# Retention and experts on one core: rotated sums and the gate product on VectorE, squares on ScalarE

## The chip, the cores and the metric

One core of one Trainium2 chip. The time is that of one launch in device microseconds, as the median of several runs. TensorE (PE) multiplies matrices; VectorE (DVE), ScalarE (ACT) and GpSimd (POOL) do the rest; SyncE (SP) issues most of the transfers. Each engine takes its instructions in the order in which they were written, and they wait for each other through semaphores.

## The reference

Eight sequences of 512 rows and 128 columns, float32, pass a retention block and a layer of eight experts. What the change touches is in the first:

```python
q = x @ q_w + q_b; k = (x @ k_w + k_b) * SCALING; v = x @ v_w + v_b; g = x @ g_w + g_b
qr = q * cos + rotate_every_two(q) * sin        # theta shift, the same for k
qk = einsum('bhmd,bhnd->bhmn', qr, kr) * mask   # 16 heads, decaying causal mask
qk = qk / clip(abs(qk.sum(-1)), 1.0, None)
out = einsum('bhmn,bhnd->bhmd', qk, v)          # 16 columns per head
out = (out - mean) / sqrt(var + 1e-05)          # per row and head
out = silu(g) * out
attn = out @ o_w + o_b
...
x = x + ga * attn                               # then: layernorm, top 2 of 8 experts, weighted sum, residual
```

## The kernel before

The kernel walks over the eight sequences (batches i = 0 to 7). Each is cut into four tiles of 128 rows (t = 0 to 3). `attention_and_tiles(i, b)` is written out once for each engine; b is the batch before, whose tail (last tile, second norm, routing) lies at the start of batch i. Between the pieces of attention stand `tile_steps(i, place)`: steps of the experts' work on 99 tiles of 128 routed rows, spread by hand over 18 places of batches 2 to 7; what is left of them runs in `last_tail` after batch 7. `keep_busy` fills places without steps with matmuls whose result nobody reads.

Per batch, TensorE projects q, the pair-swapped q, k and the pair-swapped k into PSUM (`project`, L439). VectorE's `rotate` adds the bias and multiplies with a cosine or sine table (L1026: q_cos, q_sin, k_cos, k_sin). POOL adds the two parts of each (`add_rotated`, L1413) into qT and kT. ScalarE spreads qT over heads (`part_heads`, L790) and TensorE transposes kT (L461). `values_and_gates` (L454, L455) makes v and g; ScalarE copies v and takes silu(g) (L799, L800). In batch 0 it waits, on top of that, for VectorE's `prepare_values` and `prepare_bias`, which centre columns with `centre` (L1248 to L1252).

Per tile, TensorE makes scores, VectorE masks them (L1055), TensorE multiplies with v (L499) and transposes the result back to rows (`transpose_out`, L514). Of these raw rows each head has 17 columns: 16 values whose mean is already zero, and the row sum. Then:

- ScalarE copies them out of PSUM (`copy_raw`, L830, 128x272)
- VectorE squares them, sums over each head and makes head_var (`head_variance`, L1065 to L1070)
- POOL raises head_var to the power -1/2 (L1444), multiplies silu(g) with it (gate_rstd, L1446) and multiplies the raw rows with that (gated, L1452): `gate_tile`
- TensorE transposes gated (`transpose_gated`, L522), ScalarE copies it, TensorE projects it (`out_project`, L530), VectorE adds the residual (L1096)

Eight banks of PSUM; three of them are passed round (`turn`) in the order of `FILLS`, so that TensorE can fill a bank only when the reader of the use three places earlier is done. In that order come raw3 of the batch before, hT, gatedT2, q, qrot, k, krot, oproj2, gatedT3, oproj3, kT, mod, vg0 to vg3 and so on.

POOL's queue holds, besides `gate_tile`, `add_rotated` and `gate_output`, the powers of both layer norms (`power`, L1435, L1437) and the DMAs that move single rows by index: `scatter` sends the normed rows to the experts' tiles (L1461), `gather` fetches results (L1481). Where they stand is written by hand, as `attention(4, 3, after_gates=((scatter, 1, 6, 16),), after_tile0=((gather, 0, 0, 8),))`, so that POOL's order in batch 4 is: last gate tile of batch 3, the two rotated sums, power, gate_output, ten scatters, gate tile 0, eight gathers, gate tile 1, power, gate tile 2. In batch 1 eight scatters stand between gate tiles 0 and 1. In batch 7 eight gathers stand before gate tile 0, eight scatters behind it, four behind gate tile 2 and four behind gate tile 3. SP loads the experts' rows (`load_tiles`, L343) when all scatters of a group have landed (`rows_sent`).

Of the kernel before, what the change touches and what calls it, by code (L numbers as in the profile page):

```python
# [26 lines left out]
P = 128  # L27
B, SEQ, D = 8, 512, 128
T = SEQ // P
NH, KD, HD = 16, 8, 16  # L30
VC = HD + 1
# [3 lines left out]
VH = VD // P  # L35
# [29 lines left out]
ALU = mybir.AluOpType  # L65
ACT = mybir.ActivationFunctionType
# [65 lines left out]
def program(nc, x, tables, small, vgb, ob, w13, w2, rows, results, out):  # L132
    with ExitStack() as ctx:
        def sb(name, shape, dtype=F32):
            return ctx.enter_context(nc.sbuf_tensor(name, shape, dtype))

        def sem(name):
            return ctx.enter_context(nc.semaphore(name))
# [8 lines left out]
        def weight(name):  # L147
# [23 lines left out]
        q_cos, q_sin = sb("q_cos", [P, SEQ]), sb("q_sin", [P, SEQ])  # L171
        k_cos, k_sin = sb("k_cos", [P, SEQ]), sb("k_sin", [P, SEQ])
# [9 lines left out]
        raw, raw_sq = sb("raw", [P, 2, NH, VC]), sb("raw_sq", [P, NH, VC])  # L182
        sum_sq, head_eps, head_rstd = (sb(n, [P, NH]) for n in ("sum_sq", "head_eps", "head_rstd"))
        head_var = sb("head_var", [P, 2, NH])
        gate_rstd, gated, gatedT = sb("gate_rstd", [P, 2, NH, HD]), sb("gated", [P, 2, NH, HD]), sb("gatedT", [P, VH, P])
        gates_abs, gates_sign, gates = sb("gates_abs", [P, 2, D]), sb("gates_sign", [P, 2, D]), sb("gates", [P, 2, D])
        gate_ffn = sb("gate_ffn", [P, B, D])
        ow_gated, ob_gated = sb("ow_gated", [P, VH, D]), sb("ob_gated", [P, D])
# [42 lines left out]
            sem, ("c_spread", "ln1_step", "rstd1_ready", "n_ready", "qk_ready", "heads_ready"))  # L231
        gates_step, gates_ready, ow_ready, ob_step, x_bias_ready = map(
            sem, ("gates_step", "gates_ready", "ow_ready", "ob_step", "x_bias_ready"))
        out_full, outT_ready, norm_step, head_var_ready, pool_norm_step, gated_ready, state_ready = map(
            sem, ("out_full", "outT_ready", "norm_step", "head_var_ready", "pool_norm_step", "gated_ready", "state_ready"))
        ln2_step, rstd2_ready, n2_ready, h2T_full, h2T_ready, logits_full, logits_read = map(
# [15 lines left out]
        def reader(name):  # L252

            return read_by[reader_of(name)]

        def read_at(i, name):

            who = reader_of(name)
            return sum(reader_of(n) == who for _, n in FILLS[:FILL[i, name] + 1])
# [5 lines left out]
        def bank(i, name):  # L265
            return turn[FILL[i, name] % TURNS]
# [14 lines left out]
        def back(g):  # L281
            return rows_back[g % 2], 16 * TOP * T * (g // 2 + 1)

        LN_STEPS, NORM_STEPS = 5, 2
        GATED_AT, TAIL_AT, LOGITS_AT, RANK_AT = 5, 8, 8, 11


# [482 lines left out]
        def _(act):  # L770
            read = read_by["act"]
# [21 lines left out]
            def take_values(i, t):  # L793

                if t == 0 and i > 0:
                    act.wait_ge(gated_ready, i * T)
                act.wait_ge(turn_full, filled_at(i, f"vg{t}"))
                ps = bank(i, f"vg{t}")
                act.copy(v_sb[:, t, :, 0:HD], ps[:, 0:VD].rearrange("p (h e) -> p h e", h=NH))  # L799
                act.activation(silu_g[:, t, :], ps[:, VD:2 * VD], ACT.Silu).then_inc(read, 1)  # L800
# [24 lines left out]
            def copy_raw(i, t):  # L825
                act.wait_ge(turn_full, filled_at(i, f"raw{t}"))

                if t >= 2 or i > 0:
                    act.wait_ge(gated_ready, i * T + t - 1)
                act.copy(raw[:, t % 2], bank(i, f"raw{t}")[:].rearrange("p (h c) -> p h c", h=NH)[:, :, 0:VC])\  # L830
                   .then_inc(read, 1)

            def copy_out(i, t):
                act.wait_ge(out_full, i * T + t + 1)
# [144 lines left out]
        def _(dve):  # L979
# [37 lines left out]
            def rotate(i, name):  # L1017
# [4 lines left out]
                else:  # L1022
# [4 lines left out]
                                         scalar=weight("qkb")[:, n:n + 1], in1=table(("cosq", "sinq", "cosk", "sink")[n]),  # L1027
                                         op0=ALU.add, op1=ALU.mult).then_inc(read, 1)

            def take_gates(i):  # L1030

                dve.wait_ge(turn_full, filled_at(i, "mod"))
                ps = bank(i, "mod")[:, 0:2 * D].rearrange("p (a d) -> p a d", a=2)
                if i > 0:
                    dve.wait_ge(x_bias_ready, i)
                now = gates[:]
                dve.tensor_copy(now, ps).then_inc(read, 1)
                dve.wait_ge(reader("mod"), read_at(i, "mod"))
                dve.tensor_scalar(gates_sign[:], now, 0.0, 0.5, ALU.is_ge, ALU.subtract)
                dve.scalar_tensor_tensor(out=gates_abs[:], in0=now, scalar=-1.0, in1=now,  # L1040
                                         op0=ALU.mult, op1=ALU.max).then_inc(gates_step, 1)
                dve.wait_ge(gates_step, i * 2 + 1)
                dve.tensor_scalar(gates_abs[:], gates_abs[:], 0.25, 2.0, ALU.max, ALU.mult).then_inc(gates_step, 1)
                dve.wait_ge(gates_step, (i + 1) * 2)
                dve.tensor_tensor(gates[:, 0], gates_sign[:, 0], gates_abs[:, 0], ALU.mult)
                dve.tensor_tensor(gate_ffn[:, i], gates_sign[:, 1], gates_abs[:, 1], ALU.mult).then_inc(gates_ready, 1)
# [12 lines left out]

            def head_variance(i, t):  # L1060

                dve.wait_ge(reader(f"raw{t}"), read_at(i, f"raw{t}"))
                if t or i > 0:
                    dve.wait_ge(head_var_ready, i * T + t)
                dve.tensor_tensor(raw_sq[:], raw[:, t % 2], raw[:, t % 2], ALU.mult).then_inc(norm_step, 1)  # L1065
                dve.wait_ge(norm_step, i * (T * NORM_STEPS) + t * NORM_STEPS + 1)
                dve.tensor_reduce(sum_sq[:], raw_sq[:, :, 0:HD], AX.X, ALU.add)
                dve.tensor_scalar(head_eps[:], raw_sq[:, :, HD], 1.0, LN_EPS, ALU.max, ALU.mult).then_inc(norm_step, 1)
                dve.wait_ge(norm_step, i * (T * NORM_STEPS) + t * NORM_STEPS + 2)
                dve.scalar_tensor_tensor(out=head_var[:, t % 2], in0=sum_sq[:], scalar=1.0 / HD, in1=head_eps[:],  # L1070
                                         op0=ALU.mult, op1=ALU.add).then_inc(head_var_ready, 1)

            def add_state(i, t):

# [201 lines left out]
            def tile_steps(i, place):  # L1276
                for step in steps_at(i, place):
                    tile_step(step)

            def attention_and_tiles(i, b):  # L1280
# [5 lines left out]
                rotate(i, "q")  # L1286
                tile_steps(i, 2)
                rotate(i, "qrot")
                tile_steps(i, 3)
                rotate(i, "k")  # L1290
                rotate(i, "krot")
                if i == 0:
                    prepare_values()
                if b is not None:
# [108 lines left out]

        @block.gpsimd
        def _(pool):
            def add_rotated(i, n):

                if i > 0:
                    pool.wait_ge(out_full, i * T)
                to, a, b, names = ((qT, q_cos, q_sin, ("q", "qrot")), (kT, k_cos, k_sin, ("k", "krot")))[n]  # L1410
                for name in names:
                    pool.wait_ge(reader(name), read_at(i, name))
                pool.tensor_tensor(to[:], a[:], b[:], ALU.add).then_inc(qk_ready, 1)  # L1413

            def gate_output(i):

                if i == 0:
# [21 lines left out]
            def gate_tile(i, t):  # L1439

                pool.wait_ge(head_var_ready, i * T + t + 1)
                pool.wait_ge(reader(f"vg{t}"), read_at(i, f"vg{t}"))
                base = 2 * t
                pool.tensor_tensor(head_rstd[:], head_var[:, t % 2], minus_half[:], ALU.pow).then_inc(pool_norm_step, 1)  # L1444
                pool.wait_ge(pool_norm_step, i * (2 * T) + base + 1)
                pool.tensor_tensor(gate_rstd[:, t % 2], silu_g[:, t, :].rearrange("p (h e) -> p h e", h=NH),  # L1446
                                   head_rstd[:].unsqueeze(2).to_broadcast([P, NH, HD]), ALU.mult).then_inc(pool_norm_step, 1)
                pool.wait_ge(pool_norm_step, i * (2 * T) + base + 2)

                if t >= 2 or i > 0:  # L1450
                    pool.wait_ge(turn_full, filled_at(i if t >= 2 else i - 1, f"gatedT{(t - 2) % T}"))
                pool.tensor_tensor(gated[:, t % 2], raw[:, t % 2, :, 0:HD], gate_rstd[:, t % 2], ALU.mult).then_inc(gated_ready, 1)  # L1452

            def scatter(n, first, end):

# [38 lines left out]
            def attention(i, b, after_gates=(), after_tile0=(), after_tile2=()):  # L1494

                if b is not None:
                    gate_tile(b, T - 1)
                add_rotated(i, 0)
                add_rotated(i, 1)
                if b is not None:  # L1500
                    power(b, norm[1], ln2_step, rstd2_step, rstd2_ready)
                gate_output(i)
                for move, *which in after_gates:
                    move(*which)
                gate_tile(i, 0)
                for move, *which in after_tile0:
                    move(*which)
                gate_tile(i, 1)
                if i < B - 1:
                    power(i + 1, norm[0], ln1_step, rstd1_step, rstd1_ready)  # L1510
                gate_tile(i, 2)
                for move, *which in after_tile2:
                    move(*which)
# [114 lines left out]
```

## Time and profile before

| | |
|---|---|
| median of 3 runs | 571.99 us (571.98 to 572.13) |
| profiled execution, its own time | 568.68 us |
| its span, first to last instruction | 566.4 us |
| mean granted clock of TensorE | 0.978 |
| busy: PE, DVE, ACT, POOL | 505.0, 316.7, 252.1, 323.4 us |
| share of the span: PE, DVE, ACT, POOL | 89%, 56%, 45%, 57% |
| chain that ended last, by engine | PE 65%, POOL 14%, issue 7%, DVE 6%, ACT 5%, DMA 3% |

The chain follows the work that ended last back to the start. An idle time in brackets behind a row is that of the engine ahead of this instruction, with what ended it; "issue" is time for which the profile shows no releaser.

### The profile page before, as it was taken

The numbers are of one execution on the slowest core, as the hardware profiler recorded it, in microseconds if no ns is written. First come the engines' busy times: TensorE is split into PE (matmuls) and PEld (weight loads), VectorE is DVE, ScalarE is ACT, GpSimd is POOL, SyncE is SP. The second block draws the span as 40 slices with busy tenths as digits, with TensorE's granted clock in tenths as the row PEclk, the third lists the DMA queues.
The fourth block names the chain that finished last, engine by engine and source line by source line (L and its number), as shares of the span: only waits on it lengthen the run. The fifth ranks groups of instructions, "written<-read, shape, count | busy, mean of one in ns | idle before, by whom it ended". The sixth has DMA issues, their size and how long they took to land.

```text
span 566.4 us, 11099 instructions
## 1 busy us (share of the span) xinstructions
PE 505.0 (89%) x3443; PEld 321.6 (57%) x3443; DVE 316.7 (56%) x1047; ACT 252.1 (45%) x699; POOL 323.4 (57%) x305
## 2 busy tenths in 40 slices
PE   5899999789998999998989998999899997999930
PEld 4556656545665567555655665566556655566620
DVE  2748568357744875566558744755567633543422
ACT  2302441353357324522573367437543365676720
POOL 3324717862364267788723856625657885672752
PEclk9999999999999999999999999999999998999975
DMA  8630030302001100131020200220012024455231
GB/s 272 250 126 1 1 128 26 85 18 110 1 24 63 51 29 24 34 100 34 20 60 1 76 20 27 78 72 24 20 45 65 28 67 118 127 158 132 80 116 42
DMA packets 42245, 39.01 MB, mean 69 GB/s; under 512 B 3280, under 2 KB 37072, under 8 KB 41936
## 3 DMA queue, kind: packets, MB, share of 16 engines
q1 hardware_dynamic: 38096, 29.89, 17.1%
q0 software_dynamic: 4096, 8.43, 5.2%
q8 instruction: 31, 0.51, 0.4%
q14 instruction: 22, 0.18, 0.1%
HBM read 18.96 MB, written 19.35 MB: 68 GB/s over the span
## 4 chain that ended last, share of the span: by engine, by line
PE 65%; POOL 14%; issue 7%; DVE 6%; ACT 5%; DMA 3%; POOLq 0%; SPq 0%; DVEq 0%; ACTq 0%
PE bank L595 12%; PE bank L471 11%; PE bank L621 7%; PE bank L499 4%; POOL head_rstd L1444 4%; POOL rows L1461 4%; PE bank L638 4%; PE bank L613 4%; PE bank L439 3%; PE bank L454 3%; PE bank L493 3%; PE bank L514 2%; POOL y_back L1481 2%; PE bank L585 2%; PE bank L530 2%
## 5 line engine op out<-in xcount | busy, mean ns | idle before, releaser
L1444 POOL TENSOR_TENSOR head_rstd<-head_var,minus_half 128x16 f32<-128x16 f32 x32 | 93.2, 2912 | 121.3 <-DVE head_var L1070 121.1
L1055 DVE TENSOR_TENSOR probs<-bank,tab 128x512 f32<-128x512 f32 x128 | 82.4, 685 | 44.7 <-PE bank L499 22.3
L595 PE MATMUL bank<-w_sb,xT 128*128 x198 | 102.6, 601 | 0.0
L1232 DVE TENSOR_TENSOR act_sb<-silu_h,bank 128x256 f32<-128x256 f32 x99 | 41.3, 418 | 81.3 <-ACT silu_h L875 76.3
L471 PE MATMUL bank<-q_heads,kT 32*128 32x512 f32 x256 | 84.0, 639 | 0.4
L1481 POOL DMA_INDIRECT y_back<-results,dest x64 | 61.1, 955 | 38.7 <-DMA results<-y_rows 20.0
L1461 POOL DMA_INDIRECT rows<-h_rows,dest x64 | 63.5, 992 | 22.5 <-issue 18.7
L621 PE MATMUL bank<-w_sb,actT 128*128 x396 | 62.7, 282 | 0.6 <-ACT y_rows L889 0.6
L875 ACT ACTIVATE silu_h<-bank 128x256 f32<-128x256 f32 x99 | 38.0, 384 | 50.9 <-PE bank L595 50.8
L613 PEld LDWEIGHTS bank<-tab,act_sb 128*128 128x128 f32 x198 | 26.0, 141 | 59.3 <-issue 40.9
L638 PEld LDWEIGHTS bank<-tab 128*128 128x128 f32 x312 | 41.0, 193 | 29.4 <-issue 22.9
L621 PEld LDWEIGHTS bank<-w_sb,actT 128*128 128x128 f32 x396 | 52.4, 193 | 2.0 <-issue 1.2
L869 ACT COPY xT<-bank 128x128 f32<-128x128 f32 x99 | 26.2, 265 | 57.6 <-PE bank L585 57.5
L638 PE MATMUL bank<-tab 128*128 128x128 f32 x312 | 50.7, 291 | 0.0
L454 PE MATMUL bank<-sml,hT 128*128 128x512 f32 x64 | 33.4, 604 | 8.9 <-ACT k_rows L804 7.5
L613 PE MATMUL bank<-tab,act_sb 128*128 128x128 f32 x198 | 38.8, 278 | 2.8 <-DVE act_sb L1232 1.1
L835 ACT COPY outT<-bank 128x512 f32<-128x512 f32 x32 | 18.7, 586 | 47.6 <-PE bank L499 47.6
L889 ACT ACTIVATE y_rows<-bank,tile_rows 128x128 f32<-128x128 f32 x99 | 36.4, 368 | 6.0 <-PE bank L621 2.7
L881 ACT COPY actT<-bank 128x256 f32<-128x256 f32 x99 | 36.5, 368 | 3.1 <-PE bank L613 2.5
L839 ACT COPY gatedT<-bank 128x256 f32<-128x256 f32 x32 | 11.8, 370 | 57.2 <-PE bank L522 57.2
L499 PE MATMUL bank<-probs,v_sb 128*32 128x128 f32 x1024 | 34.6, 276 | 1.1 <-DVE probs L1055 1.1
L471 PEld LDWEIGHTS bank<-q_heads,kT 32*128 32x128 f32 x256 | 24.8, 183 | 18.3 <-issue 10.1
(151 smaller groups left out, 850.9 us busy)
## 6 DMA issues: line engine op xcount, KB each, us to landing
tile_rows<-rows SPq DMA_DIRECT2D x15, 322.5 KB, 4.5
results<-y_rows SPq DMA_DIRECT2D x15, 320.0 KB, 2.7
rows<-y_back SPq DMA_DIRECT2D x3, 1483.5 KB, 6.3
x_sb<-in_x SPq DMA_DIRECT2D x8, 256.0 KB
w_sb<-in_w SPq DMA_DIRECT2D x1, 2048.0 KB, 15.3
rows<-y_back SPq DMA_DIRECT2D x2, 967.5 KB, 8.6
out<-x SPq DMA_DIRECT2D x7, 256.0 KB, 3.0
tile_rows<-rows SPq DMA_DIRECT2D x6, 258.0 KB, 3.1
```

What stands on the lines that cost most here:

```text
L454: pe.matmul(ps[:], hT[:, t * P:(t + 1) * P], weight("vgw"), start=True, stop=False)
L471: filled(pe.matmul(ps[:].rearrange("p (h m) -> p h m", h=HG), kT[rows, t * P:(t + 1) * P], q_heads[rows, :, t * P:(t + 1) * P], start=True ...
L499: last = pe.matmul(ps[j * HP:(j + 1) * HP, :], v_sb[:, t, h, :], probs[:, h, :], start=(t == 0), stop=True, skip_group_check=True)
L595: pe.matmul(h_bank[k % 2][:], xT[:, k % 2, :], w13_sb[:, bass.ds(tile_experts[k % 4], 1), :].rearrange("p o c -> p (o c)"), start=True, st ...
L613: last = pe.transpose(ps[:, n * P:(n + 1) * P], act_sb[:, k % 2, n * P:(n + 1) * P], ident)
L621: last = pe.matmul(y_bank[:, 0:D], actT[:, k % 2, n * P:(n + 1) * P], w2_sb[:, bass.ds(tile_experts[k % 4], 1), n, :].rearrange("p o d -> ...
L638: pe.matmul(h_bank[k % 2][:, 0:P], ident, ident, start=True, stop=True)
L1055: dve.tensor_tensor(probs[:, g * HG:(g + 1) * HG, :], bank(i, f"score{t}{g}")[:].rearrange("p (h m) -> p h m", h=HG), causal.unsqueeze(1). ...
L1232: dve.tensor_tensor(act_sb[:, k % 2, :], silu_h[:, k % 2, :], h_bank[k % 2][:, I:2 * I], ALU.mult).then_inc(act_ready, 1)
L1444: pool.tensor_tensor(head_rstd[:], head_var[:, t % 2], minus_half[:], ALU.pow).then_inc(pool_norm_step, 1)
L1461: pool.indirect_dma_start(out=rows[n], out_offset=bass.IndirectOffsetOnAxis(ap=dest[:, way, b * T + t:b * T + t + 1], axis=0), in_=h2_rows ...
L1481: pool.indirect_dma_start(out=y_back[:, g % 2, way, t, :], out_offset=None, in_=results[GROUP_OF[g]], in_offset=bass.IndirectOffsetOnAxis( ...
```

## The change

- The two rotated sums of a batch go from POOL to VectorE: the sum for q right behind the rotation of the swapped q, the one for k right behind that of the swapped k.
- The squares go from VectorE to ScalarE, which reads the raw rows out of PSUM, ahead of the raw copy from the same bank.
- POOL's product silu(g) times head_rstd goes. VectorE multiplies silu(g) with the raw rows instead, behind head_var, and POOL multiplies that with the broadcast power.
- The waits follow: ScalarE's squares wait for head_var of the tile before, its copies and `take_values` for the products instead of for gated, VectorE's product for gated of two tiles before.

```diff
@@ copy_raw (ScalarE)
                 if t >= 2 or i > 0:
-                    act.wait_ge(gated_ready, i * T + t - 1)
-                act.copy(raw[:, t % 2], bank(i, f"raw{t}")[:].rearrange("p (h c) -> p h c", h=NH)[:, :, 0:VC])\
-                   .then_inc(read, 1)
+                    act.wait_ge(products_ready, i * T + t - 1)
+                ps = bank(i, f"raw{t}")[:].rearrange("p (h c) -> p h c", h=NH)[:, :, 0:VC]
+                if i * T + t:
+                    act.wait_ge(head_var_ready, i * T + t)
+                act.activation(raw_sq[:], ps, ACT.Square).then_inc(squares_ready, 1)
+                act.copy(raw[:, t % 2], ps).then_inc(read, 1)
@@ VectorE
+            def add_rotated(i, n):
+                if i > 0:
+                    dve.wait_ge(out_full, i * T)
+                to, a, b, last = ((qT, q_cos, q_sin, "qrot"), (kT, k_cos, k_sin, "krot"))[n]
+                dve.wait_ge(reader(last), read_at(i, last))
+                dve.tensor_tensor(to[:], a[:], b[:], ALU.add).then_inc(qk_ready, 1)
@@ head_variance (VectorE)
-                dve.wait_ge(reader(f"raw{t}"), read_at(i, f"raw{t}"))
-                if t or i > 0:
-                    dve.wait_ge(head_var_ready, i * T + t)
-                dve.tensor_tensor(raw_sq[:], raw[:, t % 2], raw[:, t % 2], ALU.mult).then_inc(norm_step, 1)
-                dve.wait_ge(norm_step, i * (T * NORM_STEPS) + t * NORM_STEPS + 1)
+                dve.wait_ge(squares_ready, i * T + t + 1)
                 dve.tensor_reduce(sum_sq[:], raw_sq[:, :, 0:HD], AX.X, ALU.add)
...
                                          op0=ALU.mult, op1=ALU.add).then_inc(head_var_ready, 1)
+                dve.wait_ge(reader(f"raw{t}"), read_at(i, f"raw{t}"))
+                dve.wait_ge(reader(f"vg{t}"), read_at(i, f"vg{t}"))
+                if i * T + t >= 2:
+                    dve.wait_ge(gated_ready, i * T + t - 1)
+                dve.tensor_tensor(gate_raw[:, t % 2], silu_g[:, t, :].rearrange("p (h e) -> p h e", h=NH),
+                                  raw[:, t % 2, :, 0:HD], ALU.mult).then_inc(products_ready, 1)
@@ attention_and_tiles (VectorE)
                 rotate(i, "qrot")
+                add_rotated(i, 0)
                 tile_steps(i, 3)
                 rotate(i, "k")
                 rotate(i, "krot")
+                add_rotated(i, 1)
@@ gate_tile (POOL)
                 pool.wait_ge(head_var_ready, i * T + t + 1)
-                pool.wait_ge(reader(f"vg{t}"), read_at(i, f"vg{t}"))
-                base = 2 * t
+                if i * T + t:
+                    pool.wait_ge(gated_ready, i * T + t)
                 pool.tensor_tensor(head_rstd[:], head_var[:, t % 2], minus_half[:], ALU.pow).then_inc(pool_norm_step, 1)
-                pool.tensor_tensor(gate_rstd[:, t % 2], silu_g[:, t, :].rearrange("p (h e) -> p h e", h=NH),
-                                   head_rstd[:].unsqueeze(2).to_broadcast([P, NH, HD]), ALU.mult).then_inc(pool_norm_step, 1)
+                pool.wait_ge(pool_norm_step, i * T + t + 1)
+                pool.wait_ge(products_ready, i * T + t + 1)
...
-                pool.tensor_tensor(gated[:, t % 2], raw[:, t % 2, :, 0:HD], gate_rstd[:, t % 2], ALU.mult).then_inc(gated_ready, 1)
+                pool.tensor_tensor(gated[:, t % 2], gate_raw[:, t % 2], head_rstd[:].unsqueeze(2).to_broadcast([P, NH, HD]),
+                                   ALU.mult).then_inc(gated_ready, 1)
@@ attention (POOL)
-                add_rotated(i, 0)
-                add_rotated(i, 1)
@@ take_values (ScalarE)
-                    act.wait_ge(gated_ready, i * T)
+                    act.wait_ge(products_ready, i * T)
```

## Rows read from the trace of the kernel before

**Rows 1.** Waits of TensorE: us in total, times, longest us.

```profile
PE bank L454 <- ACT k_rows L804: 7.5, 5, 1.5
PE bank L522 <- POOL gated L1452: 7.1, 6, 2.6
```

**Rows 2.** Groups by line: busy us, mean ns of one, idle before them.

```profile
L1446 POOL TENSOR_TENSOR gate_rstd<-silu_g,head_rstd 128x256 f32<-128x256 f32 x32 | 20.1, 628 | 2.5
...
L1435 POOL TENSOR_TENSOR norm_rstd<-norm_rstd,minus_half 128x4 f32<-128x4 f32 x16 | 16.5, 1028 | 16.9 <-DVE norm_rstd L999 16.9
...
L1065 DVE TENSOR_TENSOR raw_sq<-raw 128x272 f32<-128x272 f32 x32 | 14.5, 454 | 21.7 <-ACT raw L830 21.5
...
L1413 POOL TENSOR_TENSOR qT<-q_cos,q_sin 128x512 f32<-128x512 f32 x8 | 10.2, 1270 | 10.0 <-DVE q_sin L1026 10.0
...
L969 ACT ACT_TABLE_LOAD x1 | 1.3, 1283 | 0.7 <-PEq L1619 0.7
```

**Rows 3.** Timeline of batch 0: start us, us, instruction, idle before.

```profile
16.56 1.27 POOL L1413 TENSOR_TENSOR kT<-k_cos,k_sin 128x512 f32<-128x512 f32 x1 [0.45 <-DVE k_sin L1026]
16.77 1.08 DVE L1250 TENSOR_SCALAR v_mean<-v_mean 128x16 f32<-128x16 f32 x1
...
18.81 0.17 DVE L1250 TENSOR_SCALAR bias_mean<-bias_mean 128x16 f32<-128x16 f32 x1
...
23.27 1.10 PE L454 MATMUL bank<-sml,hT 128*128 128x512 f32 x2 [1.40 <-issue]
```

**Rows 4.** Timeline at batch 1's start, then around the two long waits.

```profile
59.31 0.60 PE L429 MATMUL bank<-tab,n_sb 128*128 128x128 f32 x4
59.51 0.39 ACT L830 COPY raw<-bank 128x272 f32<-128x272 f32 x1 [0.75 <-PE bank L514]
...
59.95 0.78 ACT L778 ACTIVATE hT<-bank,modT 128x512 f32<-128x512 f32 x1
...
62.03 0.75 DVE L1026 SCALAR_TENSOR_TENSOR q_cos<-bank,sml,tab 128x512 f32<-128x512 f32 x1 [0.91 <-PE bank L439]
...
67.61 0.87 DVE L986 BATCH_NORM_STATS2 norm_stats<-x 128x6 f32<-128x128 f32 x4
...
104.20 0.62 POOL L1446 TENSOR_TENSOR gate_rstd<-silu_g,head_rstd 128x256 f32<-128x256 f32 x1
104.91 0.68 POOL L1452 TENSOR_TENSOR gated<-raw,gate_rstd 128x256 f32<-128x256 f32 x1
...
105.64 0.44 PE L522 MATMUL bank<-tab,gated 128*128 128x128 f32 x2 [2.50 <-POOL gated L1452]
...
266.82 0.44 PE L522 MATMUL bank<-tab,gated 128*128 128x128 f32 x2 [2.59 <-POOL gated L1452]
```

**Rows 5.** Timeline of VectorE and POOL at three places.

```profile
53.64 1.20 POOL L1435 TENSOR_TENSOR norm_rstd<-norm_rstd,minus_half 128x4 f32<-128x4 f32 x1
...
220.81 0.68 POOL L1452 TENSOR_TENSOR gated<-raw,gate_rstd 128x256 f32<-128x256 f32 x1
221.00 0.80 DVE L1065 TENSOR_TENSOR raw_sq<-raw 128x272 f32<-128x272 f32 x1 [3.26 <-ACT raw L830]
...
446.13 2.90 POOL L1444 TENSOR_TENSOR head_rstd<-head_var,minus_half 128x16 f32<-128x16 f32 x1 [0.32 <-DVE head_var L1070]
...
447.65 0.69 DVE L1354 TENSOR_TENSOR x<-y_sum,x 128x512 f32<-128x512 f32 x1
```

**Rows 6.** Timeline behind batch 7: two ScalarE instructions, then TensorE's wait.

```profile
451.80 0.39 ACT L830 COPY raw<-bank 128x272 f32<-128x272 f32 x1
...
452.08 0.27 ACT L869 COPY xT<-bank 128x128 f32<-128x128 f32 x1
...
469.26 0.33 PE L585 MATMUL bank<-tab,tile_rows 128*128 128x128 f32 x1 [2.50 <-DMA tile_rows<-rows]
```

**Rows 7.** Stretches: us, busy (instructions) per engine, PEclk, DMA share, GB/s.

```profile
105.60:108.00 2.40, 1.85 (x14) 1.62 (x14) 0.42 (x2) 1.45 (x4) 2.32 (x3) 1.00 0.68 193
...
470.00:473.00 3.00, 3.00 (x12) 2.12 (x10) 0.42 (x1) 1.12 (x3) 2.27 (x3) 0.50 0.36 104
```

More of the change, by code:

```diff
@@ L184, in program @@
         head_var = sb("head_var", [P, 2, NH])
-        gate_rstd, gated, gatedT = sb("gate_rstd", [P, 2, NH, HD]), sb("gated", [P, 2, NH, HD]), sb("gatedT", [P, VH, P])
+        gate_raw, gated, gatedT = sb("gate_raw", [P, 2, NH, HD]), sb("gated", [P, 2, NH, HD]), sb("gatedT", [P, VH, P])
         gates_abs, gates_sign, gates = sb("gates_abs", [P, 2, D]), sb("gates_sign", [P, 2, D]), sb("gates", [P, 2, D])
@@ L233, in program @@
             sem, ("gates_step", "gates_ready", "ow_ready", "ob_step", "x_bias_ready"))
+        squares_ready, products_ready = sem("squares_ready"), sem("products_ready")
         out_full, outT_ready, norm_step, head_var_ready, pool_norm_step, gated_ready, state_ready = map(
@@ L282, in back @@
             return rows_back[g % 2], 16 * TOP * T * (g // 2 + 1)
-        LN_STEPS, NORM_STEPS = 5, 2
+        LN_STEPS = 5
         GATED_AT, TAIL_AT, LOGITS_AT, RANK_AT = 5, 8, 8, 11
@@ L1060, in head_variance @@
             def head_variance(i, t):
-                dve.wait_ge(reader(f"raw{t}"), read_at(i, f"raw{t}"))
-                if t or i > 0:
-                    dve.wait_ge(head_var_ready, i * T + t)
-                dve.tensor_tensor(raw_sq[:], raw[:, t % 2], raw[:, t % 2], ALU.mult).then_inc(norm_step, 1)
-                dve.wait_ge(norm_step, i * (T * NORM_STEPS) + t * NORM_STEPS + 1)
+                dve.wait_ge(squares_ready, i * T + t + 1)
                 dve.tensor_reduce(sum_sq[:], raw_sq[:, :, 0:HD], AX.X, ALU.add)
                 dve.tensor_scalar(head_eps[:], raw_sq[:, :, HD], 1.0, LN_EPS, ALU.max, ALU.mult).then_inc(norm_step, 1)
-                dve.wait_ge(norm_step, i * (T * NORM_STEPS) + t * NORM_STEPS + 2)
+                dve.wait_ge(norm_step, i * T + t + 1)
                 dve.scalar_tensor_tensor(out=head_var[:, t % 2], in0=sum_sq[:], scalar=1.0 / HD, in1=head_eps[:],
                                          op0=ALU.mult, op1=ALU.add).then_inc(head_var_ready, 1)
+                dve.wait_ge(reader(f"raw{t}"), read_at(i, f"raw{t}"))
[4 more added lines that the diff above has]
+                                  raw[:, t % 2, :, 0:HD], ALU.mult).then_inc(products_ready, 1)
             def add_state(i, t):
@@ L1405, in _ @@
         def _(pool):
[L1406 to L1413, printed above, removed]
             def gate_output(i):
@@ L1441, in gate_tile @@
                 pool.wait_ge(head_var_ready, i * T + t + 1)
-                pool.wait_ge(reader(f"vg{t}"), read_at(i, f"vg{t}"))
-                base = 2 * t
+                if i * T + t:
+                    pool.wait_ge(gated_ready, i * T + t)
                 pool.tensor_tensor(head_rstd[:], head_var[:, t % 2], minus_half[:], ALU.pow).then_inc(pool_norm_step, 1)
-                pool.wait_ge(pool_norm_step, i * (2 * T) + base + 1)
-                pool.tensor_tensor(gate_rstd[:, t % 2], silu_g[:, t, :].rearrange("p (h e) -> p h e", h=NH),
-                                   head_rstd[:].unsqueeze(2).to_broadcast([P, NH, HD]), ALU.mult).then_inc(pool_norm_step, 1)
-                pool.wait_ge(pool_norm_step, i * (2 * T) + base + 2)
+                pool.wait_ge(pool_norm_step, i * T + t + 1)
+                pool.wait_ge(products_ready, i * T + t + 1)
                 if t >= 2 or i > 0:
                     pool.wait_ge(turn_full, filled_at(i if t >= 2 else i - 1, f"gatedT{(t - 2) % T}"))
-                pool.tensor_tensor(gated[:, t % 2], raw[:, t % 2, :, 0:HD], gate_rstd[:, t % 2], ALU.mult).then_inc(gated_ready, 1)
+                pool.tensor_tensor(gated[:, t % 2], gate_raw[:, t % 2], head_rstd[:].unsqueeze(2).to_broadcast([P, NH, HD]),
+                                   ALU.mult).then_inc(gated_ready, 1)
             def scatter(n, first, end):
```

## The prediction

> **What bounds the kernel now.** I read the shares of the page first (they stand in the table): TensorE is busy 89% of the span, so a change on the other three engines pays only where TensorE stands still. The list of its waits comes next; two lines of it matter here [rows 1]. The 7.5 us before L454 are five waits of 1.5 us for ScalarE's copy of k; there ScalarE comes to `part_heads` out of its own tile steps, not out of a late qT, so they stay. The 7.1 us before L522 are six waits for POOL's gated rows, of 0.24, 2.50, 0.57, 0.59, 2.59 and 0.60 us (the two long ones stand in rows 4): this is what the change can remove. One more wait hangs on POOL: the 2.50 us before L585 at 469.26, where TensorE waits for a load of tile rows that follows POOL's last scatters [rows 6]. In all other stretches POOL's work is covered by TensorE's.
>
> **What each part costs.** The rotated sums leave POOL (16 instructions of 1.27 us) and become 16 VectorE instructions. A sum of two SBUF tensors of the same shape took VectorE 0.69 us [rows 2, 5]; with its handoff I count 0.75, an estimate from that row. The squares leave VectorE (32 of 0.454 us) and are replaced there by the product silu(g)*raw, 256 instead of 272 elements: about 0.43, so VectorE's load per tile stays. The square on ScalarE reads what the raw copy reads. That copy lasts 0.39 us, but the next ScalarE instruction started 0.28 us after it [rows 6]; so a square delays the raw copy by 0.28 (bound 0.39, if the two do not overlap). On POOL the step `gate_rstd` goes: the next one started 0.71 us after it did [rows 4]. The remaining product has the broadcast operand that gate_rstd had (0.628 us) instead of the plain one (0.68): 0.03 to 0.06 less. So a tile that POOL does back to back costs it 0.74 us less.
>
> A tile that POOL is waiting for gains more, because the square is ready when the raw copy used to be, and VectorE's 0.45 us for the squares fall out of the chain. However, the new product starts on VectorE a few hundredths after head_var, ahead of the power on POOL. Before, a power that started at 53.64 beside a VectorE sum of two SBUF tensors took 1.20 us instead of the line's 1.03 [rows 2, 5]; I charge 0.2 us for this (bounds 0 and 0.43). Gain 0.45 + 0.74 - 0.2 = 1.0 us per tile.
>
> Now place by place, in order of time.
>
> *Batch 0.* VectorE runs without a gap from the first rotation to the last bias row, and TensorE waits for it 1.40 us before L454 [rows 3]; the profile names no releaser, but `values_and_gates` waits there for `prepare_values` and `prepare_bias`. Two sums in that queue cost 2 x 0.75 = 1.5 us, with no cover. Against it, the first L1250 took 1.08 us, its twin 0.17 [rows 3]: it started inside POOL's kT sum (16.56 to 17.83) and ended with it, so it was held by it. With the sum on VectorE nothing holds it, and 0.9 us come back. Net +0.6 (bounds 0 and 1.5).
>
> *Batches 3, 5, 6, 7 at their start.* ScalarE copies raw3, then makes hT. hT started at 59.95, when TensorE's transposes (59.31 + 0.60) were done, 0.44 after the copy [rows 4]. With a square ahead, hT can start 0.56 after: 0.12 late (bound 0.23, if nothing overlaps), and TensorE with it. The rotated sums fall into gaps of VectorE. 4 x 0.12 = +0.5. Their POOL work was covered before and is still.
>
> *Batches 1, 2, 4 at their start.* The same +0.12; but here TensorE waited for gated (0.24, 0.57, 0.59). Those waits go, for 1.0 us is more than each. What is late next is VectorE: in batch 1 the qT sum goes in behind two rotations (q_cos at 62.03 + 0.12, then 0.75 and a handoff of 0.1 for each: 63.8) and pushes k_cos, k_sin, kT and the residual sums, behind which norm_stats (67.61) waits [rows 4]. If the sum runs at once, norm_stats starts at 67.53; if it meets POOL's gated product it can be held: a VectorE product that started at 221.00, in POOL's gated product of 220.81 to 221.49, took 0.80 us instead of 0.44 [rows 5]. That gives 67.95. Sum and product come up within 0.1 us of each other, so I take the middle. The same working gives -0.25 to +0.11 for batch 2 and -0.44 to -0.05 for batch 4. Sum -0.2 (bounds -0.8 and +0.4).
>
> *The two long waits* (2.50 and 2.59 us, at 105.64 and 266.82 [rows 4]). POOL is on the chain without a break there, through scatters, gathers and gate tiles: one gate tile before the first wait, two between norm and the second. 0.74 + 1.48 = -2.2. The rest of these waits stays, as the DMA issues of POOL do.
>
> *The tail.* From raw2 of batch 7 the chain is VectorE, POOL's gate tile 2, four scatters, gate tile 3, four scatters, the load, L585. Tile 2 gains 1.0, tile 3 0.74: -1.8 of the 2.50 us. The 0.60 us of the sixth L522 wait only let TensorE arrive earlier, so about 1.2 us of wait remain. Behind this wait the granted clock fell: from 470 to 473 TensorE was busy all 3.00 us at 0.50, which is 1.2 GHz [rows 7]. Had it been 2.4 GHz, the work would have taken half, -1.5 us (up to -1.8 with the edges). After the equally long wait that ended at 105.64 it stayed at 1.00 [rows 7]; so I take it that after 1.2 us it stays, with 3 chances in 4. From there to the last tile TensorE is packed, and the end moves with it.
>
> Sum: +0.6 + 0.5 - 0.2 - 2.2 - 1.8 = -3.1 us, with the clock -4.6. The profiled execution took 568.68 us (566.4 of span), so it would take 564.1; the median of the runs is 571.99, 3.3 above it, and from that I forecast 567.4.
>
> The new waits add nothing: raw t is only filled after TensorE has read gated t-2, so VectorE's wait for `gated_ready` and ScalarE's for `products_ready` are met when they are reached; ScalarE's wait for `head_var_ready` is for the tile before.
>
> **A rule against the change.** In rows 5 a power of 2.90 us ran on POOL from 446.13, and VectorE's sums of two SBUF tensors ran inside it, the last at 447.65 in its usual 0.69 us: a power does not hold VectorE. The Trainium skill (SBUF — State Buffer, Who interferes with whom) says that a VectorE instruction with two SBUF inputs contends with a GpSimd instruction that reads SBUF, and that whichever issues first gets the shared ports for the whole instruction. The held instructions of 53.64 and 221.00 agree with it; the sums inside the power do not. By it, a product that comes second would stand for the whole power.
>
> **Rivals.**
> 1. *The clock falls in the tail all the same.* The sum without it: 571.99 - 3.1 = 568.9.
> 2. *The tail does not move*, since the load waits for something else than POOL's scatter. Then the 1.8 and the 1.5 stay away: 570.7. Against it: in the code that load waits for `rows_sent` of group 3, which these scatters raise.
> 3. *Slower: the power holds the product* (its place: `head_variance` and the first instruction behind it). If the power gets to SBUF first, VectorE stands until it ends, some 2.9 us. At each batch start the rotation of q would come 1.9 us late (2.9 less the 0.91 + 0.12 us that VectorE idles ahead of q_cos [rows 4]), and TensorE, which needs the banks back, too: 7 x 1.9 = +13 us at least, so 585. It decides as soon as the power gets there before the product. Rows 5 speak against it.
> 4. *ScalarE's square needs another table.* One load of 1.28 us serves Silu, Tanh, Identity and Copy now [rows 2]. Two loads for each of 32 squares would be 64 x 1.28 = 82 us, so 654. No row shows Square; I hold it to be unlikely.
> 5. *The costs are at their upper bounds.* Batch 0 +1.5, the starts +0.9 and +0.4, the power held 0.43 (-1.5 in the tail), no clock: 1.5 + 0.9 + 0.4 - 2.2 - 1.5 = -0.9, so 571.1, which a measurement cannot tell from no change (0.2% of the time is 1.1 us).
>
> **How the numbers follow.** Forecast with the clock held 0.52, rival 1 0.18, rival 2 0.08, rival 3 0.05, rival 4 0.03, rival 5 0.12; the last 0.02 is for a loss of a few us that I do not see. The range from 565.6 (the low bounds of the starts, the full 1.8 of the clock and some 0.7 of spread between runs) to 571.1 takes in the forecast and rivals 1, 2 and 5. Faster by over 0.2%: the forecast, rivals 1 and 2, less a little: 0.77. Within 0.2%: rival 5, 0.13. Slower: 0.10.
>
> **What would show it.** VectorE 317 to some 327 us busy, ScalarE 252 to 265, POOL 323 to 283. L454 of batch 0 some 0.6 us later; the first L1250 at 0.17. The waits for gated at 2.5 us shrink to about 1.8 and 1.1, the four short ones go. L585's wait falls to about 1.2 us, and 1.00 is granted behind it. The forecast is wrong if the product or the sums take over 0.8 us, if a table load stands among the squares, or if TensorE gets new waits for VectorE at the starts of batches.

## The result and the profile after

The changed kernel took 566.03 us (median of four runs: 563.82, 565.17, 566.89, 566.95) against 572.06 us of the kernel before on the same chip (571.98 to 573.97). The ratio is 0.9881, 95% interval 0.9843 to 0.9919: faster, as forecast, and by more than forecast. On the shown median of 571.99 the ratio gives 565.2 us, 0.4 below the low end of the range.

The profiled execution of the changed kernel took 563.82 us (span 562.0) against 568.68 us (566.4) of the profiled one before: 4.86 us less, where the forecast had 4.6. So profile and medians tell two stories, and the second is what the experiments had to find.

The page's busy times, TensorE's granted clock in 40 slices, and the chain by engine, after:

```profile
PE 503.7 (90%) x3443; PEld 320.3 (57%) x3443; DVE 324.2 (58%) x1063; ACT 259.9 (46%) x731; POOL 283.0 (50%) x257
...
PEclk9999999999999999999999999999999999999985
...
PE 68%; POOL 8%; ACT 7%; DVE 6%; issue 6%; DMA 4%; POOLq 0%; SPq 0%; DVEq 0%; ACTq 0%
```

POOL lost 40 us of work and fell from 14% to 8% of the chain. Now TensorE's waits (us in total, times, longest us):

```profile
PE bank L455 <- ACT k_rows L805: 7.6, 5, 1.5
...
PE bank L523 <- POOL gated L1458: 2.3, 2, 1.2
...
PE bank L455 <- issue: 1.9, 1, 1.9
PE bank L538 <- ACT n_sb L812: 1.6, 2, 0.9
...
PE bank L586 <- DMA tile_rows<-rows: 1.3, 1, 1.3
PE bank L523 <- DVE k_cos L1030: 1.3, 3, 0.6
PE bank L440 <- ACT hT L779: 1.2, 4, 0.3
```

Against [rows 1] the waits for gated fell from 7.1 us in six to 2.3 in two. Three of the six came back as waits for VectorE's k_cos (1.3 us). L455 (L454 before) waits 0.5 us longer in batch 0.

### The profile page after: what moved, and what is told of

Same layout as the page of the kernel before. It is cut to its first block, busy times and chain, and to the rows that moved or that the text cites. A ratio compares the mean times of both kernels' runs of the same rounds, so it can differ in the third digit from the quotient of the medians.

```text
span 562.0 us, 11100 instructions
## 1 busy us (share of the span) xinstructions
PE 503.7 (90%) x3443; PEld 320.3 (57%) x3443; DVE 324.2 (58%) x1063; ACT 259.9 (46%) x731; POOL 283.0 (50%) x257
## 4 chain that ended last, share of the span: by engine, by line
PE 68%; POOL 8%; ACT 7%; DVE 6%; issue 6%; DMA 4%; POOLq 0%; SPq 0%; DVEq 0%; ACTq 0%
PE bank L472 12%; PE bank L596 10%; PE bank L622 6%; PE bank L440 5%; PE bank L500 5%; PE bank L639 5%; PE bank L494 4%; PE bank L455 4%; PE bank L614 3%; PE bank L515 3%; POOL y_back L1488 2%; POOL rows L1468 2%; PE bank L531 2%; POOL head_rstd L1452 2%; PE bank L508 2%
## 5 line engine op out<-in xcount | busy, mean ns | idle before, releaser
L1452 POOL TENSOR_TENSOR head_rstd<-head_var,minus_half 128x16 f32<-128x16 f32 x32 | 96.6, 3018 | 125.8 <-DVE head_var L1078 125.5
L622 PE MATMUL bank<-w_sb,actT 128*128 x396 | 62.4, 280 | 0.7 <-ACT y_rows L893 0.7
L622 PEld LDWEIGHTS bank<-w_sb,actT 128*128 128x128 f32 x396 | 51.9, 191 | 2.1 <-issue 1.2
L1443 POOL TENSOR_TENSOR norm_rstd<-norm_rstd,minus_half 128x4 f32<-128x4 f32 x16 | 16.5, 1031 | 51.0 <-DVE norm_rstd L1003 51.0
L455 PE MATMUL bank<-sml,hT 128*128 128x512 f32 x64 | 33.4, 603 | 9.5 <-ACT k_rows L805 7.6
```

The lines of the kernel that those rows point to most:

```text
L455: pe.matmul(ps[:], hT[:, t * P:(t + 1) * P], weight("vgw"), start=True, stop=False)
L622: last = pe.matmul(y_bank[:, 0:D], actT[:, k % 2, n * P:(n + 1) * P], w2_sb[:, bass.ds(tile_experts[k % 4], 1), n, :].rearrange("p o d -> ...
```

## The experiments

Each was timed in five rounds beside the kernel before. e1 to e4, e5 to e8 and e9 to e12 shared a chip and its runs of before: medians 571.75 (23 runs), 572.05 (17) and 572.21 us (23), each spread from about 569 to 575. No kernel leaves out work; e4 to e7 add matmuls of the identity that nobody reads.

**e1, the changed kernel again**, without an edit.

> The changed kernel once more, for its spread and as the measure for the other kernels. Theory A (the sum of the prediction, place by place, with the clock kept in the tail) expects 4.6 us below the kernel before, so a ratio of 0.992. Theory B (a clock that falls in some executions and not in others, in both kernels, adds to it) expects the runs to lie apart by 2 us or more, in step with the mean granted clock that each run lists, and a ratio of 0.988.

Measured: 564.38 us (563.82 to 567.0), ratio 0.988 (0.9839 to 0.9921); span 562.8. The median gain is again over 6 us, the profiled one again smaller.

**e2, the sums alone** (from before), and **e3, the gate tiles alone** (the changed kernel, sums back on POOL):

```
e2: -  pool: add_rotated(i, 0); add_rotated(i, 1)
    +  dve, behind rotate(i, "qrot"): add_rotated(i, 0)
    +  dve, behind rotate(i, "krot"): add_rotated(i, 1)
e3: the reverse edit, from the changed kernel
```

> Only the two rotated sums go to VectorE; squares, products and gate tiles as before. Theory A expects no gain: +0.6 us in batch 0 where the sums stand in VectorE's queue, the waits for gated stay and only the two short waits for kT go, so +0.3 to +1 us (ratio 1.001). The rival (POOL was the brake as an engine, whatever is taken from it helps) expects half the gain, 2 to 3 us faster.

> Only the gate tiles change (squares on ScalarE, product on VectorE, POOL keeps the power and one product); the rotated sums stay on POOL. Theory A expects more than the whole change gives: no +0.6 us in batch 0, no sums in VectorE's queue at the starts of batches 1, 2 and 4, the same gains at the two long waits (some 2.8 us), in the tail (1.4 to 1.8) and by the clock (1.6): 5 to 6 us faster, ratio 0.990. The rival (freeing POOL of the sums matters too) expects 2 to 3 us faster.

Measured: e2 573.92 us (569.45 to 574.5), ratio 1.0008 (0.9979 to 1.0036); its waits for gated are 7.3 us in six, L454's wait in batch 0 is 1.91. e3 563.01 us (561.74 to 563.8), ratio 0.9841 (0.9802 to 0.9879); its waits for gated are 2.2 us in two, L455's is 1.40. The gate tiles hold the whole gain; the sums give nothing, and e3's median is 1.4 us below e1's.

**e4, the kernel before, TensorE kept busy ahead of the tail's load wait:**

```
+  if k == FIRST_TILE[3]:
+      pe.wait_ge(act_ready, next_h[0] - 1)
+      for _ in range(10):
+          pe.matmul(h_bank[next_h[0] % 2][:, 0:P], ident, ident, ...)
   if k == CHUNKS[c][1]:
       pe.wait_ge(tiles_loaded[c % RING], ...)
```

> The kernel before, with ten matmuls of 128 columns whose result nobody reads (some 2.2 us) put into the wait of 2.50 us ahead of the tile load behind batch 7. No work of the result changes. Theory A (the idle wait lets the granted clock fall, which costs 1.5 to 1.8 us behind it) expects 1.5 us faster (0.997), a span of 564.9 and 1.00 granted from 470 to 473. The rival (the fall has another cause, or costs nothing at the end) expects the same time.

Measured: 570.86 us (567.61 to 573.16), ratio 0.999 (0.9961 to 1.002). Its profile has no fall of the clock in the tail, but one behind the wait at 106. The expected 1.5 us did not show: the median is 0.9 us lower, and the interval of the ratio includes 1. The twelve runs stand on three levels, two with a clock of 0.982 or more (568.1 us and less), six with 0.978 or 0.979, four with 0.974 or less (572.5 and more). One filled wait is not enough to settle the median.

**e5, e6, e7: the long waits filled** in the kernel before, the changed one and e3: the matmuls of e4, the same ahead of the two long waits for gated, and more of the fillers that batch 0 already had.

```
+  if (i, t) in ((1, 1), (4, 1)):
+      ...
+      for _ in range(10):      # 5 in e6, e7; tail: 10, 5, 5
+          pe.matmul(h_bank[next_h[0] % 2][:, 0:P], ident, ident, ...)
   pe.wait_ge(gated_ready, i * T + t + 1)
...
-  keep_busy(i, 5, 13)
+  keep_busy(i, 5, 19)          # 21 in e6, 19 in e7
```

> The kernel before with matmuls whose result nobody reads in all of TensorE's long idle waits: 1.3 us of them in batch 0, 2.2 us each ahead of the two long waits for gated and ahead of the tile load behind batch 7. Theory B (the granted clock falls now and then behind these waits, each fall costs up to 1.7 us, and the kernel before has about two in its median run) expects the falls and most of the spread to go: some 567 us in nearly every run, 4 to 5 us (0.8%) below the kernel before. The rival (the spread of the runs has another cause) expects the same median and the same spread of 5 to 6 us.

> The changed kernel with the same filling, shorter where its waits are shorter (1.8 us in batch 0, 1.1 us each at the three other places). Theory B expects 563.8 us with a spread below 1 us, hardly less than the changed kernel's fastest runs, and 3.1 us (the prediction's sum without any clock) below the filled kernel before. The rival expects no change of median or spread, and a distance of 6 us or more to the filled kernel before.

> The gate tiles alone, as in the third run, with the waits filled (1.3 us in batch 0, 1.1 us at the other three). Theory B expects some 562 us, 1 to 1.5 us below the filled changed kernel (VectorE's queue without the sums: 0.7 us in batch 0, 0.2 us at each of three batch starts) and the fastest of all. The rival (the sums cost nothing) expects the same as the filled changed kernel.

Measured: e5 569.86 us (567.3 to 571.56), ratio 0.9963 (0.9939 to 0.9987); e6 565.97 (563.83 to 569.24), 0.9886 (0.9847 to 0.9924); e7 563.4 (561.49 to 563.65), 0.9832 (0.9801 to 0.9863). In e5 the mean granted clock of 11 of 12 runs is 0.981 or more; of the 63 runs of the kernel before, one reaches that. Filling idle time, which does no useful work, made the kernel before 2.2 us faster. It is less than the 4 to 5 us that were expected. The changed kernel gains nothing by it. Between the filled kernels the change is worth 569.86 - 565.97 = 3.9 us; the sum without the clock had forecast 3.1. But not all falls are gone: two of e6's six runs have a clock of 0.979 (568.76 and 569.24 us), and its profile, of the first of them, shows a fall:

```profile
536.00:540.00 4.00, 3.62 (x14) 2.54 (x15) 0.65 (x2) 1.14 (x4) 3.09 (x4) 0.57 0.45 119
```

Among the runs of 0.981 or more the distance is 569.79 - 564.80 = 5.0 us. e5 and e6 still spread by 4 to 5 us, e5's eleven runs of 0.981 or more by 3.3, so the clock is not the only thing that varies. e7's median is 2.6 us below e6's, where 1 to 1.5 were expected for the sums in VectorE's queue.

**e8, the product alone:** squares back on VectorE, sums on POOL; only the product on VectorE and one product on POOL stay.

```
e3 ->
-  act.activation(raw_sq[:], ps, ACT.Square).then_inc(squares_ready, 1)
+  dve.tensor_tensor(raw_sq[:], raw[:, t % 2], raw[:, t % 2], ALU.mult)
```

> Of the gate tiles only the product moves: VectorE multiplies silu(g) with the raw rows and POOL keeps the power and one product, but VectorE squares as before, and the rotated sums stay on POOL. Theory A expects nearly the gate tiles' whole gain, 562.5 to 564.5 us: POOL's 0.74 us per tile at the two long waits and in the tail count in full, the chain of a tile is 0.45 us longer than with ScalarE's squares, but no hT comes 0.12 us late at seven batch starts. The rival (the squares on ScalarE are what shortens the chain) expects half the gain at most, 567 us or more.

Measured: 563.42 us (562.07 to 564.53), ratio 0.9845 (0.9814 to 0.9876), span 560.4. Its waits of TensorE:

```profile
PE bank L523 <- POOL gated L1458: 2.2, 2, 1.3
PE bank L586 <- DMA tile_rows<-rows: 2.1, 1, 2.1
...
PE bank L455 <- issue: 1.4, 1, 1.4
```

The gain of e3 is there without the squares. They are worth 0.8 us in the tail (L586 waits 2.1 here, 1.3 in e3) and 0.7 us in batch 0 (see below), and cost 0.14 us at the transposes of a batch (0.34 before L440 with them, 0.20 without).

**e9, the squares alone** (from before: the square moves to ScalarE, both gate products stay on POOL).

```
+  act.activation(raw_sq[:], ps, ACT.Square).then_inc(squares_ready, 1)
   act.copy(raw[:, t % 2], ps).then_inc(read, 1)
...
-  dve.tensor_tensor(raw_sq[:], raw[:, t % 2], raw[:, t % 2], ALU.mult)
+  dve.wait_ge(squares_ready, i * T + t + 1)
```

> The kernel before with only the squares moved to ScalarE (sums and both gate products stay on POOL). Theory A (only POOL's chain of gate tiles counts): the two long waits before the gated rows stay at 2.5 us each, because the tile's own work on POOL is as long as before; the transposes at the start of a batch come 0.1 to 0.2 us late each, the tail gains at most 0.5. Time 571.5 to 573, ratio 0.999 to 1.002. Rival (the squares are a part of the gain, since e3 with them was 0.4 us below e8 without): 1 us or more faster than before, ratio at or below 0.998.

Measured: 572.53 us (570.05 to 576.75), ratio 1.0007 (0.9982 to 1.0031); 6.1 us of waits for gated stay, the longest of 2.6. The rival is out: squares alone give nothing.

**e10, e11, e12: is it the sum of expert outputs?** In e6's profile VectorE waited 2.38 us for a late landing of batch 5's expert outputs, with activations behind it that TensorE then waited 2.52 us for. So a second theory of the spread: move that sum three steps later, in the changed kernel, the one before and e8.

```
-COMBINED_AT = {2: 14, 3: 20, 4: 32, 5: 41}
+COMBINED_AT = {2: 14, 3: 20, 4: 32, 5: 44}
```

> The changed kernel with the sum of batch 5's expert outputs on VectorE three tile steps later (44 instead of 41). Theory C (part of the spread between runs comes from the write of expert results whose landing holds this sum, and the activations queued behind it): the highest runs fall away, the spread shrinks from 3.1 us to under 2, the lowest run stays at about 563.8, the median falls to 563.8 to 564.5. Rival (the spread is the clock alone): lowest, median and highest as in e1 and the first runs (563.8, 565, 567).

> The same edit in the kernel before. Theory C: the runs above 573 get rarer and the median falls by 0.5 to 1.5 us (570.5 to 571.5), while the lowest stays at 569, since the clock falls of its three long waits remain. Rival (clock alone): median and spread as before (571.9, 568.9 to 574.8). If C holds alike for both kernels, e10 over e11 is again near 0.988; if the late write strikes the kernel before more often, the ratio of e10 to e11 moves to 0.991 to 0.992, which is the profile's 4.6 us.

> The product alone (e8) with the same later sum. Theory A and C: as e8 or better, 562 to 563 us, ratio 0.982 to 0.985, and the fastest version of all. Rival (clock alone): as e8, 563.4, with a spread of 2.5 us.

Measured: e10 566.6 us (564.42 to 567.43), ratio 0.9896 (0.9867 to 0.9925); e11 573.68 (569.31 to 574.54), 1.0005 (0.9976 to 1.0034); e12 564.49 (562.82 to 565.06), 0.986 (0.9833 to 0.9888). The theory falls: no median went down, and the spreads stay near 3, 5 and 2 us. e10 over e11 is 566.6 / 573.68 = 0.988, as before. But e11 gave the missing evidence by its profile, taken in an execution of 573.99 us. Three stretches of it (us, busy and instructions per engine, granted clock, DMA share, GB/s):

```profile
106.00:113.00 7.00, 6.04 (x49) 4.97 (x50) 0.42 (x2) 2.55 (x6) 5.71 (x6) 0.52 0.32 86
269.00:273.00 4.00, 2.82 (x7) 1.67 (x8) 0.04 (x1) 0.71 (x3) 3.84 (x5) 0.63 0.01 4
474.00:478.00 4.00, 3.61 (x12) 2.40 (x13) 0.42 (x1) 1.28 (x4) 3.07 (x4) 0.61 0.64 175
```

Here the clock is at its lower level, 1.2 GHz, for most of the stretch behind each of the three 2.5 us waits. In the profile on which the prediction rests it was so behind the last alone [rows 7]. This execution took 573.99 - 568.68 = 5.3 us more. Beside the profile before, TensorE's rows come 0.81 us later ahead of the first fall (L454 at 24.08 against 23.27), 3.36 behind it (L522 at 270.18 against 266.82) and 4.96 behind the second (L454 at 294.18 against 289.22). So the two falls cost 2.55 and 1.60 us, and the 0.81 us arose ahead of the first of these waits.

The mean granted clock of an execution goes with the number of falls ahead of its last matmuls. Of all fourteen profiles, the five without one have 0.981 to 0.983 (the changed kernel's two, e5, e7, e8), the six with one 0.978 or 0.979 (before, e3, e4, e6, e10, e12), the three with three 0.969 to 0.972 (e2, e9, e11). So the kernel before runs at several levels of time. Of the 63 runs of the kernel before, 22 have a clock of 0.976 or more (median 569.7 us), 16 of 0.975 (571.9), 25 of 0.972 or less, nearly all of them 0.969 (573.9). No profile has 0.975; that these runs had two falls is inferred from their place between the others. Of the changed kernel's ten runs (the first four and e1) six have 0.982 or more (564.1), four 0.977 to 0.979 (566.9). Where these four fell no profile shows, but two profiles with a clock of 0.978 show places that the changed kernel has, too. e10's fell in batch 0, where L455 had waited 1.90 us (first line), e3's behind the first of the shortened waits for gated, of 1.18 us (second line):

```profile
24.00:30.00 6.00, 5.48 (x11) 2.30 (x12) 2.22 (x8) 1.60 (x6) 2.40 (x3) 0.72 0.03 12
```

```profile
107.00:110.00 3.00, 3.00 (x37) 2.30 (x37) 0.00 (x0) 1.21 (x3) 2.36 (x2) 0.50 0.01 2
```

In batch 0 e2 fell, too, with a wait of 1.91 us; the two profiles of the changed kernel, with the same wait, do not show it, and no profile of a kernel that waits 1.40 us there does.

## Why the prediction was wrong

The direction holds, and so do the path through POOL's gate tiles and most of the parts; the size missed. Term by term, as shifts of the same TensorE instruction between the two profiles (for batch 0, L454 at 23.27 and L455 at 23.76):

| term | forecast | measured |
|---|---|---|
| batch 0, up to L454 | +0.6 | +0.49 |
| batch 0, the scores at 38 us | none | -0.36 |
| starts of batches 3, 5, 6, 7 | +0.5 | +0.77 |
| starts of batches 1, 2, 4 | -0.2 | +0.18 + 0.19 - 0.01 = +0.36 |
| two long waits | -0.74, -1.48 | -1.31, -1.50 |
| tail, up to L586 | -1.8 | -1.44 |
| clock behind it, up to L546 | -1.5 | -1.59 |
| sum | -4.6 | -4.58 |

That the two sums agree is luck: four terms miss by 0.36 to 0.57 us (the scores, the starts of batches 1, 2 and 4, the first long wait and the tail), and the misses cancel. Behind L546 0.28 us is lost again (the last L621 at 543.29, L622 now at 538.99).

The TensorE rows at the places of [rows 3, 4, 6] after:

```profile
23.76 1.10 PE L455 MATMUL bank<-sml,hT 128*128 128x512 f32 x2 [1.91 <-issue]
...
61.05 3.70 PE L440 MATMUL bank<-hT,sml 128*128 128x512 f32 x8 [0.34 <-ACT hT L779]
...
65.95 0.41 PE L523 MATMUL bank<-tab,gated 128*128 128x128 f32 x2 [0.31 <-DVE k_cos L1030]
...
104.64 0.44 PE L523 MATMUL bank<-tab,gated 128*128 128x128 f32 x2 [1.17 <-POOL gated L1458]
...
264.65 0.44 PE L523 MATMUL bank<-tab,gated 128*128 128x128 f32 x2 [1.10 <-POOL gated L1458]
...
466.27 0.33 PE L586 MATMUL bank<-tab,tile_rows 128*128 128x128 f32 x1 [1.32 <-DMA tile_rows<-rows]
```

**The step that failed** is the clock, and the way from the profile to the median. The prediction said of the wait that ended at 105.64 that behind it the clock "stayed at 1.00", and took from this that after a wait of 1.2 us it stays; then it carried the 3.3 us by which the median lay above the profile over to the changed kernel as they were. That is the term which was mis-sized: the changed kernel's median lies 566.03 - 563.82 = 2.2 us above its profiled execution in the first runs, and e1's 0.2 us below its own (564.38 and 564.55). What the 3.3 us were made of the levels show. The median stands on the level of 0.975, 571.9 - 569.7 = 2.2 us above that of the profiled execution, which by the clock is one fall more; 41 of the 63 runs before stand on that level or below it in clock, and e2's, e4's, e9's and e11's profiles have falls behind the long waits for gated. The other 1.0 us lies between the profiled execution, 568.68, and the median of its own level; part of it may be the start, as e5's and e11's profiles are 0.68 and 0.81 us behind it at L454 of batch 0 already. The change shortens the two waits from 2.5 to 1.17 and 1.10 us, and six of its ten runs have the clock of a profile without a fall, against one of the 63. It does not rule a fall out, as e3's behind 1.18 us shows.

How much of the gain is clock can only be estimated. The medians differ by 572.06 - 566.03 = 6.0 us in the first runs and 7.4 in e1. Less the 3.9 us between e5 and e6 that leaves 2.1 to 3.5; less the 5.0 between their runs of high clock, 1.0 to 2.4. These figures hold what filling costs e5 itself: its tail wait ended 0.98 us late (the load's matmul at 470.86 instead of 469.26, where the rows ahead of it were 0.62 us behind).

On the falls behind waits the Trainium skill (TensorE: Matmul & The Clock Gate, HAM oscillation — how this bites in real kernels) describes a kernel whose waits of TensorE for a DMA put its clock back to the lower level, so that the next work starts slow. The traces agree that such falls happen, here behind waits for POOL as well: 0.52 and 0.63 behind those of 2.5 us in e11, 0.61 behind the one for a load.

**Batch 0.** As forecast: two sums of 0.69 us in VectorE's queue, and the stalled step now takes 0.18 us. Its 1.91 us of wait has a price that was not forecast: it, too, is a place where the clock can fall (e10, e2). But most of the loss comes back 15 us later, in a term that the prediction did not have. VectorE masks scores behind the variance of tile 0, and TensorE's next six matmuls for scores wait for that mask. With the squares gone from VectorE the mask starts no later, though TensorE is 0.48 us late; before, then after:

```profile
38.13 0.69 DVE L1055 TENSOR_TENSOR probs<-bank,tab 128x512 f32<-128x512 f32 x1 [0.32 <-issue]
...
38.27 2.08 PE L471 MATMUL bank<-q_heads,kT 32*128 32x512 f32 x6
```

```profile
38.09 0.68 DVE L1067 TENSOR_TENSOR probs<-bank,tab 128x512 f32<-128x512 f32 x1
...
38.75 1.73 PE L472 MATMUL bank<-q_heads,kT 32*128 32x512 f32 x6
```

The same six take 1.73 us in e9, with the squares alone moved, and 2.41 in e8, with both the squares and the product on VectorE. So it is the squares.

**Batch starts.** ScalarE's order at batch 1:

```profile
59.64 0.40 ACT L834 ACTIVATE raw_sq<-bank 128x272 f32<-128x272 f32 x1 [0.75 <-PE bank L515]
59.94 0.38 ACT L835 COPY raw<-bank 128x272 f32<-128x272 f32 x1
60.20 0.79 ACT L779 ACTIVATE hT<-bank,modT 128x512 f32<-128x512 f32 x1
```

hT starts 0.56 us after the square, the forecast's figure. The matmuls wait 0.34 us for it instead of 0.20, so 0.14 for the forecast 0.12; the batches lost 0.15, 0.20, 0.27 and 0.15. At batches 1, 2 and 4 the feared hold came true. VectorE and then POOL at batch 1:

```profile
60.72 0.42 DVE L1085 TENSOR_TENSOR gate_raw<-silu_g,raw 128x256 f32<-128x256 f32 x1
62.30 0.75 DVE L1030 SCALAR_TENSOR_TENSOR q_cos<-bank,sml,tab 128x512 f32<-128x512 f32 x1 [1.16 <-PE bank L440]
...
64.01 1.14 DVE L1040 TENSOR_TENSOR qT<-q_cos,q_sin 128x512 f32<-128x512 f32 x1
```

```profile
60.86 3.04 POOL L1452 TENSOR_TENSOR head_rstd<-head_var,minus_half 128x16 f32<-128x16 f32 x1 [1.83 <-DVE head_var L1078]
63.98 0.62 POOL L1458 TENSOR_TENSOR gated<-gate_raw,head_rstd 128x256 f32<-128x256 f32 x1
```

The qT sum began 0.03 us behind POOL's product and took 1.14 us instead of 0.69, at 113.96 and 224.30 too. The forecast had taken the middle of held and free; held was right (+0.36 us, where the bound for held was +0.4), and the k_cos rotations behind it are the new waits of 0.31, 0.65 and 0.31 us. With that, two of the prediction's own signs of being wrong came true, a sum of over 0.8 us and new waits for VectorE. They are not the reason for the miss: they made the change slower, and it came out faster.

**The long waits.** The second is exact to 0.02 us. The first gained 0.57 us more: 0.2 because one scatter took 1.16 us before and 0.96 now, the rest at POOL's gate tile of 88.2. There, before, POOL's two products held VectorE's routing twice (`slot_of` 0.74 us for two, now 0.28; `tile_expert` 0.49, now 0.15); the one product that is left holds it once (`slot`, 0.61 instead of 0.18). The forecast had looked at whom the new product holds, not at whom the removed one had held.

**Rivals.** The power did not hold the product: in the rows of batch 1 the product kept its time, and q_cos behind it started on its own wait for TensorE, inside the power. The power took 3.04 instead of 2.91 us: 0.13, where 0.2 was charged. The groups by line bear it out for all 32 tiles and answer the rival of the table, too:

```profile
L1085 DVE TENSOR_TENSOR gate_raw<-silu_g,raw 128x256 f32<-128x256 f32 x32 | 13.7, 427 | 0.0
...
L834 ACT ACTIVATE raw_sq<-bank 128x272 f32<-128x272 f32 x32 | 12.7, 396 | 25.5 <-PE bank L515 24.8
...
L1040 DVE TENSOR_TENSOR qT<-q_cos,q_sin 128x512 f32<-128x512 f32 x8 | 6.9, 860 | 0.8
...
L973 ACT ACT_TABLE_LOAD x1 | 1.3, 1283 | 0.7 <-PEq L1624 0.7
```

One load, as before. The costs did not reach the upper bounds of the last rival, though the starts came near theirs (0.77 of 0.9, 0.36 of 0.4). The tail did move, by 1.44 of the 1.8 us. POOL's part came out as forecast: its last scatter starts at 460.59 instead of 464.02, 3.43 us earlier, of which 1.55 were gained ahead of the tail, so 1.88. But that scatter took 2.73 us to land instead of 2.29. Behind the wait of 1.32 us the clock stayed up:

```profile
470.00:473.00 3.00, 3.00 (x21) 2.39 (x22) 0.84 (x5) 1.41 (x5) 2.39 (x3) 1.00 0.24 62
```

**What stays open.** Whether the clock falls behind a given wait differs from run to run; what decides it no run here shows. e12's profile has a fall in the tail behind a wait of 2.0 us, e8's has none behind 2.1. The length alone is not it: e3 fell behind 1.18 us, and none of the fourteen profiles shows a fall behind any of the five waits of 1.5 us for `k_rows`. Where the clock fell in the changed kernel's four runs of 0.977 to 0.979, and what spreads the runs of one level, e5's and e6's among them, beside the late landing seen in e6, were not settled either.

## What to carry to other kernels

Before a forecast is added to a median, ask what the distance between the profiled execution and the median is made of: here the granted clocks of the runs stood on levels, and by these levels two thirds of the distance were a cost of the same waits that the change shortens. Price every wait of TensorE that is as long as one behind which the clock fell as if it could fall there, too. And do one part alone: the product by itself (e8, 563.42 us) gives what the whole change gives, while the sums moved to VectorE (573.92 us alone, against 571.75) give nothing.

## What was not expected of the hardware

Matmuls that nobody reads, put into idle waits, made the kernel before 2.2 us faster (569.86 against 572.05). A square on ScalarE of 0.40 us delayed the copy behind it by 0.30 us, and that copy of 0.38 us the next instruction by 0.26: successive instructions there overlap. A VectorE operation of one SBUF input (`tile_expert`, 0.49 us instead of 0.15) was slow inside POOL's product, while one of two SBUF inputs ran inside a power at its usual time: what POOL does matters, not only that it is busy.
